# One of two streams of row copies moves from SyncE's queue to GpSimd's queue

## The edit

The 24 copies of a stack that write `w.k` are issued by GpSimd, the 24 that write `w.q` by SyncE as before. Each kind has semaphores of its own in the fast program, and PE holds for both, each to half the old count. GpSimd's program `fast_pool` has the same holds as SyncE's. The general program keeps all copies on SyncE.

```diff
+        self.stack_early_k = sem("stack_early_k")
+        self.stack_late_k = sem("stack_late_k")
...
+    HALF_STACKED = STACKED // 2
...
-    def stack_sp(sp, b, g):
-
-        for which, (to, parts) in enumerate(((w.q, PARTS_Q), (w.k, PARTS_K))):
+    def stacked_done(g, which):
+        if which == 1 and not general:
+            return (s.stack_early_k, s.stack_late_k)[g]
+        return (s.stack_early, s.stack_late)[g]
+
+    def stack(eng, g, whiches):
+
+        for which in whiches:
+            to, parts = ((w.q, PARTS_Q), (w.k, PARTS_K))[which]
             for term, part in enumerate(parts):
                 for h in range(4 * g, 4 * g + 4):
-                    sp.dma_start(to[DH * term:DH * term + DH, h, :], w.parts[DH * h:DH * h + DH, which, part, :])\
-                        .then_inc((s.stack_early, s.stack_late)[g], 16)
+                    eng.dma_start(to[DH * term:DH * term + DH, h, :], w.parts[DH * h:DH * h + DH, which, part, :])\
+                        .then_inc(stacked_done(g, which), 16)
...
         if phase == 0 and scored:
-            hold(pe, s.stack_early, (b + 1) * STACKED)
+            hold(pe, s.stack_early, (b + 1) * HALF_STACKED)
+            hold(pe, s.stack_early_k, (b + 1) * HALF_STACKED)
...
         if phase == 2:
-            hold(pe, s.stack_late, (b + 1) * STACKED)
+            hold(pe, s.stack_late, (b + 1) * HALF_STACKED)
+            hold(pe, s.stack_late_k, (b + 1) * HALF_STACKED)
...
+    def body_pool(pool, b, back, front):
+        if back:
+            hold(pool, s.scores_t, b * 128)
+        stack(pool, 1, (1,))
+        if front:
+            hold(pool, s.third_parts, b * 4 + 8)
+            hold(pool, s.scores_t, b * 128 + 64)
+            stack(pool, 0, (1,))
+
+    def fast_pool(pool):
+        pool.wait_ge(s.third_parts, 4)
+        stack(pool, 0, (1,))
+        body_pool(pool, 0, False, True)
+        with pool.Fori(1, B - 1) as b:
+            body_pool(pool, b, True, True)
+        body_pool(pool, B - 1, True, False)
+
     def body_sp(sp, b, back, front):
         if back:
             hold(sp, s.scores_t, b * 128)
-        stack_sp(sp, b, 1)
+        stack(sp, 1, (0,))
         if back:
             sp_image(sp, b - 1)
         if front:
             hold(sp, s.third_parts, b * 4 + 8)
             hold(sp, s.scores_t, b * 128 + 64)
-            stack_sp(sp, b + 1, 0)
+            stack(sp, 0, (0,))
```

More of the change, by code:

```diff
@@ L1938, in body_sp @@
             hold(sp, s.scores_t, b * 128 + 64)
-            stack_sp(sp, b + 1, 0)
+            stack(sp, 0, (0,))
     def fast_sp(sp):
         sp.wait_ge(s.third_parts, 4)
-        stack_sp(sp, 0, 0)
+        stack(sp, 0, (0,))
         body_sp(sp, 0, False, True)
@@ L1957, in general_pe @@
             for done in (s.stack_early, s.stack_late):
-                hold(pe, done, (b + 1) * STACKED)
+                hold(pe, done, (b - first) * STACKED + (STACKED + B * HALF_STACKED))
             hold(pe, s.v_out, b * 2 + 2)
@@ L2033, in general_sp @@
             for g in range(GROUPS):
-                stack_sp(sp, b, g)
+                stack(sp, g, (0, 1))
             sp_image(sp, b)
-    return (general_pe, general_act, general_dve, general_sp) if general else (fast_pe, fast_act, fast_dve, fast_sp)
+    return (general_pe, general_act, general_dve, general_sp) if general else (fast_pe, fast_act, fast_dve, fast_sp, fast_pool)
 def attention_and_experts(nc, mem, w, out_dram):
@@ L2083, in _ @@
             again(dve, 2)
+        @block.gpsimd
+        def _(pool):
+            once(pool, 4)
         @block.sync
```

## The program it belongs to

```python
x = x + _L0_conv_ref(_gn(x), gamma, beta)        # log and exp of 2048 symmetric 32x32 matrices
t = _to_tokens(x)                                # (16, 1024, 128)
t = t + _L1_attn_ref(_ln_t(t), Wq, Wk, Wv, Wo, bo)
t = t + _L1_ffn_ref(_ln_t(t), ...)               # four experts of low rank

def _L1_attn_ref(x, Wq, Wk, Wv, Wo, bo):         # HEADS = 8, DIM_HEAD = 16, TOPK = 32
    q, k, v = ((x @ W).reshape(b, n, h, dh).transpose(0, 2, 1, 3) for W in (Wq, Wk, Wv))
    dots = jnp.einsum('bhnd,bhmd->bhnm', q, k) * SCALE
    top_dots, top_inds = jax.lax.top_k(dots, TOPK)
    attn = jax.nn.softmax(top_dots, axis=-1)
    out = jnp.einsum('bhnk,bhnkd->bhnd', attn, vg)    # vg: the rows top_inds of v
    out = out.transpose(0, 2, 1, 3).reshape(b, n, h * dh)
    return out @ Wo + bo
```

## The kernel as it stood

| | |
|---|---|
| median of 3 runs | 8456.51 us |
| profiled execution, its own time | 8471.08 us |
| its span, first to last instruction | 8469.4 us |
| PE busy | 6627.2 us, 78% |
| DVE busy | 5570.2 us, 66% |
| ACT busy | 3654.8 us, 43% |
| GpSimd busy | 2582.8 us, 30%, all of it before the attention |
| SyncE's copies into w_q and w_k | 768 each |
| mean granted TensorE clock | 0.864 |

### Its profile

The page is one execution under the profiler, slowest core; times in us unless marked ns, Lnnn a source line. Parts: engine busy times, 40 slices in busy tenths (PEclk is TensorE's granted clock), DMA queues, the critical chain, the costliest instruction groups (busy, mean ns, idle before and its releaser), DMA issues. The chain is left out here.

```text
span 8469.4 us, 602390 instructions
## 1 busy us (share of the span) xinstructions
PE 6627.2 (78%) x264428; PEld 4103.6 (48%) x264428; DVE 5570.2 (66%) x15116; ACT 3654.8 (43%) x7262; POOL 2582.8 (30%) x2412
## 2 busy tenths in 40 slices
PE   3899999999999668658864777877777777777777
PEld 2677777777777556557752222222222222222222
DVE  4789888988988446743323566666666666666664
ACT  3455555555555334324431344434434444433443
POOL 1688888888887335410000000000000000000000
PEclk9999999999999889769975788778778888877788
DMA  1000000000000000000010000000000000000000
GB/s 40 1 0 0 0 0 0 0 0 0 0 0 0 0 0 0 1 2 0 0 41 19 9 18 19 12 18 19 16 19 18 13 18 18 13 17 18 16 18 6
DMA packets 58900, 82.20 MB, mean 10 GB/s; under 512 B 26101, under 2 KB 27706, under 8 KB 58426
## 3 DMA queue, kind: packets, MB, share of 16 engines
q1 hardware_dynamic: 58426, 76.45, 3.5%
HBM read 17.63 MB, written 8.39 MB: 3 GB/s over the span
## 5 line engine op out<-in xcount | busy, mean ns | idle before, releaser
L1888 DVE MAX8 w_best<-psum 128x8 f32<-128x128 f32 x8192 | 1719.7, 281 | 1118.3 <-PE psum L1431 1117.2
L1871 ACT ACTIVATE w_exp<-psum 128x512 f32<-128x512 f32 x2048 | 1156.2, 595 | 1916.8 <-PE psum L1440 1905.1
L1431 PE MATMUL psum<-w_k,w_q 96*128 96x512 bf16 x2048 | 747.0, 453 | 716.2 <-DVE w_best L1888 573.4
L1431 PEld LDWEIGHTS psum<-w_k,w_q 96*128 96x128 bf16 x2048 | 141.9, 101 | 1543.0 <-issue 1534.5
L1440 PE MATMUL psum<-w_q,w_k 99*128 99x512 bf16 x2048 | 834.9, 451 | 28.2 <-ACT w_exp L1871 17.3
L504 PEld LDWEIGHTS psum<-e_prod_u,e_j 32*32 32x32 f32 x49152 | 711.8, 106 | 190.3 <-issue 190.3
L504 PE MATMUL psum<-e_prod_u,e_j 32*32 32x64 f32 x49152 | 773.9, 216 | 36.9 <-ACT e_prod_u L586 31.3
L583 ACT ACTIVATE e_gap_sq<-e_gap 128x512 f32<-128x512 f32 x384 | 242.3, 631 | 1251.5 <-DVE e_gap L650 1251.5
L1450 PE MATMUL psum<-w_exp,w_v 128*32 128x512 f32 x4096 | 767.3, 812 | 1.1 <-ACT w_exp L1871 1.1
L672 POOL TENSOR_TENSOR e_off<-odd,e_not_eye 128x512 f32<-128x512 f32 x384 | 642.7, 1674 | 0.0
L668 POOL TENSOR_TENSOR e_diag<-odd,e_eye 128x512 f32<-128x512 f32 x384 | 490.4, 1277 | 310.5 <-PE psum L477 272.4
(11 more groups left out here) (266 smaller groups left out, 10685.0 us busy)
## 6 DMA issues: line engine op xcount, KB each, us to landing
w_q<-w_parts SPq DMA_DIRECT2D x768, 32.0 KB, 2.0
w_k<-w_parts SPq DMA_DIRECT2D x768, 32.0 KB, 2.0
odd<-in_x SPq DMA_DIRECT2D x1, 8192.0 KB, 23.3
even<-in_x SPq DMA_DIRECT2D x1, 8192.0 KB, 24.3
out<-w_t SPq DMA_DIRECT2D x16, 512.0 KB, 2.6
w_hid<-in_fc SPq DMA_DIRECT2D x2, 256.0 KB
w_wo<-in_wo SPq DMA_DIRECT2D x8, 8.0 KB
w_wq<-in_wq SPq DMA_DIRECT2D x1, 64.0 KB
```

Source lines behind the costliest of these rows:

```text
L1431: last = nc.tensor.matmul(banks[base + k], w.q[0:DEPTH, 4 * g + j, q0:q0 + P], w.k[0:DEPTH, 4 * g + j, half(k)], start=True, stop=True)
L1871: nc.scalar.activation(w.exp[x % 8][:], banks[4 + x % 2], ACT.Exp).then_inc(s.exp_done, 1)
L1888: last = nc.vector.max(w.best[:, i, o, :], banks[o // 4][:, P * (o % 4):P * (o % 4) + P])
```

## On the chip

The kernel now needs 1.0% less time.

| | before | after |
|---|---|---|
| median | 8459.78 us (4 runs, 8453.61 to 8466.92) | 8375.81 us (4 runs, 8361.13 to 8387.33) |
| ratio, 95% interval | | 0.990 (0.9879 to 0.9920) |
| profiled execution, its span | 8471.08, 8469.4 us | 8384.35, 8382.6 us |
| mean granted TensorE clock | 0.864 | 0.866 |
| PE's waits for a copy, w_k and w_q | 139.8 us, 16 times | 18.9 us, once |

The change makes the kernel 84 us faster, 1.0%.

A forecast was written before the change was run, and what follows sets the result against it. PE was held at image boundaries by SyncE's issuing of row copies. Terms -71.3, -3.1, -32 and +2 sum to -104 us against the profiled 8471.1, giving a median forecast of 8352 us, range 8290 to 8530.

The forecast's parts named there:

- The readiness: At image boundaries, PE can't start sooner than 27.7 us after the early stack's first issue, however early the copies land.
- d: Price of one w_k copy issue on GpSimd's queue, taken as 1.16 us, between bounds of 0.669 and 1.674 us.
- rival 1: At the boundaries, PE's copy wait goes entirely, with d up to 1.10 us: 8282 to 8355 us, chance 0.31.
- the forecast's own: At the boundaries, d between 1.10 and 1.32 us leaves part of PE's wait, about 2.3 us; chance 0.34.
- The wait term: PE's wait for w_k copies at phase 0 shrinks by 4.75 us at each of 15 boundaries: -71.3 us.
- the first stack: Copies ahead of the first image: the stack shortens from 32.21 to 29.1 us, -3.1 us.
- The cap of 6.56 us a boundary: Most that an early enough copy can save at a boundary: the 7.07 us wait less 0.51 us idle; -98 in all.
- The clock term: Phase 0 after each boundary runs at a higher TensorE clock once PE no longer idles: 2.1 us each, -32 us.
- The added holds: PE holds for a second semaphore at phases 0 and 2, 32 times 51 ns: +2 us at most.
- the late stack: The image's other stack starts 69.4 us before first use, so it's covered unless d reaches 2.9 us.
- Rival 2: At phase 0's hold, GpSimd's queue becomes the bound from d = 1.37 us: slower, 8573 us at 1.674; chance 0.23.
- Rival 4: During a stack, DVE keeps GpSimd from issuing: +24 us at each boundary, about 8845 us; chance 0.03.

The follow-up runs named there:

- sems_only: Kernel before the change plus only the separate semaphores and second hold, SyncE still issuing all 48 copies of a stack: 8452.35 us, ratio 0.9995.
- all_gpsimd: Changed kernel with all 48 copies of a stack issued by GpSimd, none by SyncE: 8373.31 us, ratio 0.9904 to the kernel before.
- sp_36: Kernel before the change, SyncE alone, 12 of 24 w_k copies left out of early stacks inside the loop (partly stale keys): 8386.91 us, ratio 0.9917.
- late_12us: Changed kernel with 18 small GpSimd instructions ahead of its copies of each early stack from the second image on: 8360.98 us, ratio 0.9886 to before.
- late_24us: Changed kernel with 36 small GpSimd instructions ahead of its copies of each early stack from the second image on: 8499.56 us, ratio 1.0050 to before.
- the runs of the table: Profiled executions of the kernel before, the changed kernel and five variants of the copy issuing; phase 0 and the rest summed to 3400.1 to 3429.5 us.
- the fill kernels: Matmuls with unread results added where PE waits for DVE; in phase 0, 8268.79 us on the changed kernel, 8352.28 us on the kernel before.

## Looking back

### Why the prediction was right, and where it wasn't

The forecast was 8352 us, 8290 to 8530; measured are 8376. What bounds the kernel and why the change helps was right. That the number is close is partly luck: the waits gave 23.6 us more than forecast, and the 32 us of the clock did not come (the profiled pair has 15 us back instead).

- **What bounds it** was right: PE's hold at phase 0, and behind it the time that a queue takes to issue. sems_only, all_gpsimd and sp_36 show it from three sides, and the account itself, no wait while the last copy lands before PE is ready and a wait beyond it, held in late_12us and late_24us. The readiness was 27.7 us in the forecast and is 28.0 to 31.0, 29.3 in the mean, in the change, the loop's branch in it.
- **d, the price of an issue from GpSimd,** was mis-sized. I took 1.16 us from GpSimd's copy of 512 elements; it is 0.487, under my lower bound, SyncE's 0.669 of the queue. The compute rows of GpSimd said nothing about what an issue costs it, and "the same instruction on another queue" was no floor either. With d = 0.487 GpSimd's half is complete before SyncE's, so the case that came true is rival 1, the wait that goes entirely, to which I gave 0.31, and not the forecast's own. Rival 1's own times, 8282 to 8355, miss the 8376 too, by its cap and its clock term. The wait term is -83.1 us where I had -71.3, and the first stack -14.9 where I had -3.1, just beyond rival 1's -5 to -14. The -71.3 also came from one stack, 33.85 us from first issue to PE; the mean of the 15 is 34.3.
- **The cap of 6.56 us a boundary,** -98, was not reached: 15 us are missing. The floor of 0.51 us came from a boundary without a loop's end in it. The 13 boundaries inside the loop idle longer, for the loop's branch, which the wait had covered: 11.6 us of the 15 go with the hint. Another 12 us of it sit at the start of phase 0, where the forecast had nothing. I had named what hides each added cost, but not what the removed wait itself was hiding.
- **The clock term,** -32 us, did not come. In the profiled pair phase 0 gave 14.6 and the phases behind it took 29.3, but sems_only, with the wait, has a phase 0 that is 12.7 us shorter too, and over the runs of the table phase 0 and the rest together show neither a gain nor a loss outside their spread. Phase 0's granted clock is 0.72 with the change, 0.66 and 0.68 with the wait, and 0.71 behind the longer waits of late_24us, not "nearer 0.82". I had laid the slow phases 0 to the idle time ahead of them; late_24us speaks against that, and only the fill kernels show how phase 0 gets the upper clock.
- **The added holds** at +2 us at most, and **the late stack** as covered: both right (sems_only; no wait of phase 2 for a copy).
- **Rival 2** needed d over 1.37 and fell. late_24us shows that its mechanism is real, and about how the time goes with it.
- **Rival 4,** DVE in GpSimd's way, fell: the maxima ran beside GpSimd's issues, which took 487 ns in the median. The narrow form of the Trainium skill ("SBUF — State Buffer", who interferes with whom) doesn't show either. In the change 75 issues ran beside a CAST or a TENSOR_SCALAR of DVE, and each took 487 ns; the one of 679 ns is the very first, with no work of DVE beside it. Whether these were in the two-port mode that the page speaks of, no row tells.
- **The page against the change** ("DMA: Bandwidth & Descriptors" of the Trainium skill): slower descriptors and about 1 us instead of 0.6 from GpSimd. Here the issue is cheaper (487 ns beside 589) and the landing 2.2 us beside 2.4, 1.8 with GpSimd alone. That queues share the 16 engines fits the share of 0.41 and the longer landing with two queues (SyncE's 2.4 us for 2.0, GpSimd's 2.2 us for 1.8); that only sequencer time is saved is right, and sequencer time was what PE waited for.

### What to carry to other kernels

When row copies are waited for at a low DMA share, count issues times the queue's price up to the last landing, and compare it with when the waiting engine is ready anyway; every way of getting under that point, two queues or fewer copies or a faster queue, was worth the same here. Take the price of an issue from a run of that queue, not from other instructions of its engine. And ask what the removed wait covered: here a loop's branch. Compare what moves beside the wait with a second execution of the same work before giving it a cause: here 13 us of phase 0 moved for none. The clock of phase 0, which the change didn't mend, was worth more than the wait.

### What I had not expected of the hardware

- GpSimd issues this copy (16 rows of 2 KB) in 0.487 us, in a narrower spread (487 to 679 ns) than SyncE (507 to 1862 ns).
- The branch at the end of the loop over the images leaves DVE idle for about 3 us (37.7 us at eleven boundaries), and a hint on the loop takes it away (1.9 us left). The same hint, without one on SyncE's loop, made SyncE's stacks 1.1 us shorter in the kernel before.
- Matmuls without use make the kernel 107 us faster: granted clock of phase 0 from 0.72 to 0.93, and the phase after it shorter, 880 us in sum where the kernels without them had 901 to 930.
- Phase 0 was not slower behind waits of 8.7 to 12.7 us (late_24us, 751.8 us at 0.71) than behind none (the change, 761.3 us at 0.72). What sets the clock of a phase without fillers the runs don't tell.
